# Idle products on TensorE, an earlier first weight load, and tiles 8 to 10 spread over the first steps

### What is the reference?

```python
xn = _layernorm(x, axis=-1)
qkv = xn @ w_qkv                       # w_qkv: 1024 x 3072
starts = jnp.arange(0, L - KS + 1, ST) # windows of KS = 4 rows, stride ST = 2
...                                    # softmax over each window, 8 heads
out = out.at[:, idx.reshape(-1), :].add(y.reshape(B, N * KS, C))   # y = o @ w_out + b_out
...
h = jnp.square(jax.nn.relu(jnp.einsum('bsd,fd->bsf', xn, W_fc)))
y = jnp.einsum('bsf,df->bsd', h, W_proj)
...                                    # 5 spiking steps on y, mean -> g = silu(.)
x = x + s * g
```

### What does the change do?

TensorE gets products of the identity with a constant, whose result is not used, 48 ahead of the transposes of tile 0 and 8 behind each of tiles 0 to 3. The first weight piece is issued when x tile 0 has landed and no longer when tile 2 has; x tiles 4 and 5 follow weight piece 2 (before: 3), tiles 6 and 7 piece 3 (before: 4); w_out is issued once x tile 8 has landed. The norm work of tiles 8 to 10, which stood in step 0 behind its softmax, is divided: tile 8 and the statistics of 9 ahead of step 0, the rest in the rhythm of the later steps.

```diff
@@ tensor_engine
+        def keep_warm(n):
+            for _ in range(n):
+                E.matmul(pS[:, 0:256], eye, A["cb"][:, 0:256], start=True, stop=True)
+
         E.wait_ge(d_c, 32)
+        keep_warm(48)
         for t in range(4):
             turn_xn_tile(t)
+            keep_warm(8)
@@ scalar_engine
             evacuate(g)
             if n in (15, 17, 19, 21):
                 rstd(4 + (n - 15) // 2)
+        rstd(8)
         for i in range(NA):
             if i in EARLY:
                 exps(i)
@@
             if i not in EARLY:
                 evacuate(BEFORE[i][0])
+                if i == 0:
+                    rstd(9)
                 exps(i)
             for n, g in enumerate(BEFORE[i][0 if i in EARLY else 1:]):
-                if n == 4 and 0 < i and i + 10 < NT:
+                if n == 4 and i + 10 < NT:
                     rstd(i + 10)
                 evacuate(g)
-            if i == 0:
-                rstd(8)
             take_weights(i)
-            if i == 0:
-                rstd(9)
-                rstd(10)
@@ vector_engine
         take_xn(7)
+        statistics(8)
+        normalise(8)
+        statistics(9)
         E.wait_ge(d_c, 32)
         for i in range(NA):
             compact(i)
@@
             spread(i)
-            if i == 0:
-                statistics(8)
-                normalise(8)
-                statistics(9)
-                normalise(9)
-                statistics(10)
             for kind, _s, fc in BEFORE[i]:
                 if kind == "fc":
                     square(fc)
-            if 1 <= i and i + 10 < NT:
+            if i + 10 < NT:
                 statistics(i + 10)
-            if 1 <= i and i + 9 < NT:
+            if i + 9 < NT:
                 normalise(i + 9)
@@ sync_engine
         for t in range(4, 8):
             if t % 2 == 0:
-                E.wait_ge(d_w[3 + (t - 4) // 2], 16)
+                E.wait_ge(d_w[2 + (t - 4) // 2], 16)
             load_x(t)
@@ gpsimd_engine
-        E.wait_ge(d_x0[2], 16)
+        E.wait_ge(d_x0[0], 16)
         for n in range(6):
             E.dma_start(wq3[:, :, 512 * n: 512 * (n + 1)], src[:, :, 512 * n: 512 * (n + 1)]).then_inc(d_w[n], 16)
+        E.wait_ge(d_x[0], 16)
         E.dma_start(A["wo"][:].rearrange("p (k c) -> p k c", k=8),
                     wout_d.rearrange("(k p) c -> p k c", p=128)).then_inc(d_wo, 16)
```

### Where does the old version spend its time?

The page is one execution under the profiler, slowest core; times in us unless marked ns, Lnnn a source line. Parts: engine busy times, 40 slices in busy tenths (PEclk is TensorE's granted clock), DMA queues, the critical chain, the costliest instruction groups (busy, mean ns, idle before and its releaser), DMA issues.

```text
span 1445.7 us, 20363 instructions; the slowest of 8 cores (1440.5 to 1445.7 us)
## 1 busy us (share of the span) xinstructions
PE 1396.9 (97%) x7208; PEld 663.6 (46%) x7208; DVE 687.4 (48%) x1201; ACT 391.7 (27%) x659; POOL 32.8 (2%) x47
## 2 busy tenths in 40 slices
PE   4789999999999999999999999999999999999997
PEld 2345545554554555444444444444444444444443
DVE  2165565665664456264255255255246246245245
ACT  2234333334333333202202302302302301301310
POOL 1000000000000010000000000000000000000000
PEclk9899999999999999999999999999999999999998
DMA  8985543444343356322013013013012012112102
GB/s 148 197 205 120 118 105 88 110 88 117 76 90 75 105 158 198 111 86 90 1 73 102 1 66 109 1 66 109 1 66 90 20 61 81 35 37 74 37 19 84
DMA packets 51137, 123.58 MB, mean 85 GB/s; under 512 B 3680, under 2 KB 18144, under 8 KB 50016
## 3 DMA queue, kind: packets, MB, share of 16 engines
q1 hardware_dynamic: 32944, 84.54, 17.0%
q0 software_dynamic: 18096, 37.75, 14.4%
HBM read 113.89 MB, written 46.14 MB: 111 GB/s over the span
## 4 chain that ended last, share of the span: by engine, by line
PE 93%; DMA 4%; DVE 2%; issue 1%; POOL 0%; ACT 0%; SPq 0%; DVEq 0%; ACTq 0%; POOLq 0%
PE pD L287 31%; PE pO L387 15%; PE pS L387 15%; PE pD L269 13%; PE pD L278 8%; PE pD L296 8%; DMA wq<-w_qkv 3%; PE pT L330 1%; PE pS L319 1%; PE pO L341 1%; PE pT L308 1%; DMA xs<-x 1%; DVE xnT L540 0%; POOL wq L783 0%; DVE acc L670 0%
## 5 line engine op out<-in xcount | busy, mean ns | idle before, releaser
L611 DVE TENSOR_TENSOR hsb<-hrl 128x512 bf16<-128x512 bf16 x256 | 108.2, 425 | 292.1 <-ACT hrl L410 292.1
L410 ACT ACTIVATE hrl<-pD 128x512 bf16<-128x512 f32 x256 | 152.8, 597 | 347.5 <-PE pD L287 339.6
L269 PE MATMUL pD<-xnT,wq 128*128 128x512 bf16 x1024 | 227.8, 381 | 5.1 <-DMA wq<-w_qkv 3.4
L287 PE MATMUL pD<-xnc,fcA 128*128 128x512 bf16 x1024 | 223.1, 379 | 0.0
L287 PE MATMUL pD<-xnc,fcB 128*128 128x512 bf16 x1024 | 222.3, 379 | 0.0
L269 PEld LDWEIGHTS pD<-xnT,wq 128*128 128x128 bf16 x1024 | 100.4, 98 | 127.8 <-issue 8.7
L287 PEld LDWEIGHTS pD<-xnc,fcB 128*128 128x128 bf16 x1024 | 100.2, 98 | 120.8
L287 PEld LDWEIGHTS pD<-xnc,fcA 128*128 128x128 bf16 x1024 | 99.9, 98 | 119.7
L278 PE MATMUL pD<-wq,xnT 128*128 128x512 bf16 x528 | 121.6, 383 | 9.2 <-DMA wq<-w_qkv 8.0
L492 ACT ACTIVATE gsb<-acc 128x1024 bf16<-128x1024 bf16 x32 | 33.7, 1054 | 336.6 <-DVE acc L670 336.6
L387 PE MATMUL pO<-prB,hsb 128*128 128x512 bf16 x512 | 116.1, 379 | 0.0
(11 more groups left out here) (62 smaller groups left out, 873.5 us busy)
## 6 DMA issues: line engine op xcount, KB each, us to landing
xi<-x SPq DMA_DIRECT2D x32, 512.0 KB, 4.4
out<-xi SPq DMA_DIRECT2D x32, 512.0 KB, 3.0
xt<-x SPq DMA_DIRECT2D x24, 512.0 KB, 3.6
xn_sc<-xnT SPq DMA_DIRECT2D x8, 1024.0 KB, 6.1
st_sc<-stt SPq DMA_DIRECT2D x32, 256.0 KB, 2.3
wpr_sc<-w_projT POOLq DMA_DIRECT2D x16, 512.0 KB, 5.3
xnc<-xn_sc SPq DMA_DIRECT2D x8, 1024.0 KB, 6.6
sti<-st_sc SPq DMA_DIRECT2D x32, 256.0 KB, 4.5
```

The source lines that it names most:

```text
L269: mm = E.matmul(bank[:], A["wq"][:, base: base + 128], xnT[:, kc, c0: c0 + 512], start=(kc == 0), stop=(kc == 7))
L287: mm = E.matmul(bank[:], A["fcA" if part < 16 else "fcB"][:, w0: w0 + 128], A["xnc"][:, x0: x0 + 512], start=(kc == 0), stop=(kc == 7))
L410: E.activation(dst, pD[n % 3][:], AF.Relu if kind == "fc" else AF.Copy).then_inc(a_d, 1)
L611: E.tensor_tensor(A["hsb"][:, c0: c0 + 512], hr, hr, ALU.mult).then_inc(v_h, 1)
```

### What were the times without the change?

| | us |
|---|---|
| median of 3 runs | 1447.33 |
| profiled execution, own time | 1447.39 |
| its span (slowest core; the 8 cores: 1440.5 to 1445.7) | 1445.7 |
| TensorE busy with products | 1396.9 (97%) |
| VectorE busy | 687.4 (48%) |
| ScalarE busy | 391.7 (27%) |
| GpSimd busy | 32.8 (2%) |

### Did it help?

The kernel needs nearly the same time, 0.25% less.

| | before | after |
|---|---|---|
| median, us | 1447.76 | 1443.59 |
| ratio, 95% interval | | 0.9975 (0.9966 to 0.9983) |
| profiled execution, own time, us | 1447.39 | 1443.84 |
| its span, slowest core, us | 1445.7 | 1442.1 |
| mean span of the 8 cores, us | 1443.8 | 1440.5 |

The medians are of 9 runs each; those of before hold the three of the first table. The kernel is 0.25% faster; the interval allows 0.17% to 0.34%, or 2.5 to 4.9 us. Some executions fall into a slower state (here one of the nine before, 1616.58 us): the medians of this document hold them, the ratios and intervals leave them out, and without it the median before is 1447.66.

A forecast was written before the change was run, and what follows sets the result against it. TensorE (busy 97% of the span) bounds the kernel, but waits for the last weight piece. Earlier weights 3.5 us, idle products nothing, tiles 8 to 10 about 0: 1447.33 - 3.5 = 1443.8 us, range 1440.5 to 1446.8.

The forecast's parts named there:

- What sets the end: First value tile: TensorE waits 8.04 us for the last weight piece, then is nearly always busy; arrival at 64.1 falls 3.5 us.
- The idle products: First 128 products, 29.60 us: an early clock wins under 2 us, which flows into the 8 us wait; worth nothing at the end.
- The side estimate: Start of the kernel: products before the transposes end near 13 us, delaying nothing not hidden behind the first weight piece.
- The last wait: Wait for the last weight piece: stays long, so the clock probably falls again, eight products taking 3.57 us against 1.8.
- The rival of the prediction here: At the last weight piece: a wait short enough to keep the clock up gives another 2 to 3 us; no separate chance.
- Tiles 8 to 10: Steps 0 and 1: softmax back about 4.3 us, bank wait about 2 us, step 1's 1.76 us wait goes; net about 0.
- The order of the loads: Weight stream: x tiles 4 to 7 only change places; bytes transferred ahead of the last piece stay the same.
- The way to a slower kernel: First softmax waits for late tile 9: block costs 5 us, start wins 3.5, giving 1448.8 us; slower had chance 0.07.

### Why was the prediction right?

The kernel became 4.2 us faster (1447.76 to 1443.59 us by the medians, 3.6 us by the ratio of 0.9975) because the first weight piece is issued behind x tile 0 instead of tile 2, 4.07 us earlier on the slowest cores and 3.7 us as a mean over the cores. That one line alone, put into the old kernel, gave a ratio of 0.9977 (0.9968 to 0.9986); the whole change without it gave 1.0001 (0.9992 to 1.0011). It fills a hole between x tiles and weights in which the DMA engines stood nearly idle, about 4 us wide on the slowest core before: the first bytes of the weights move only some 2 to 3 us behind their issue, and now x tiles load during that time. The forecast was 1443.8 us with this reason. That it came within 0.2 us is in part luck: it started from 1447.33, the median of three runs, and took 3.5 us off.

- **What sets the end.** The prediction said that TensorE waits for the last of six weight pieces and is nearly always busy afterwards, so that the end follows that arrival. Right: the piece is used 4.13 us earlier on the slowest core (64.11 to 59.98), 3.6 us as a mean over the cores, and the mean span fell by 3.3 us. The forecast took 3.5: an issue 3.9 us earlier (measured 4.07, mean 3.7), less a little for the x tiles that load beside it. The time from the issue to the first use of the last piece stayed at 51 us as a mean (50.8 before, 51.0 after), so that the loss was 0.1 us. The prediction did not name the idle DMA engines as the place that the time came from.
- **The idle products.** Held to be worth nothing, because what they win flows into a later wait. Right: they take about 2 us from the first 128 products (29.60 to 27.7 us), and without them the kernel measured 1443.93 instead of 1443.59. The side estimate that the products before the transposes end near 13 us holds for some cores only: on the slowest the first 48 ran from 4.70 and ended at 11.6, on two others they ended at 12.6 and the first transposes followed without a gap. The prediction also reckoned 28.9 us for 128 fast products, eight times the 3.61 that sixteen take. That is too much, since each 3.61 holds the tail of its last product; start to start sixteen take 3.45 (77.83 to 81.28), so 128 take 27.6, which is what was seen.
- **The last wait.** This step failed, without harm to the sum. The wait was said to stay long, so that the clock falls again. The clock did fall, and on the slowest core eight products again took 3.57 us; but the wait did not stay long. x tiles 4 to 7, moved one piece forward, delay piece 4 (the first of the two pieces for v), and the one wait of 8.04 us became two of 4.58 and 1.78. The eight products between the two already took 3.57 us, with a granted clock of 0.61 from 50 to 60 us, so the clock had fallen in the first wait. The rival of the prediction here, a last wait short enough to keep the clock up, failed on the whole for that reason: the stretch behind the last piece stayed at 17.2 us as a mean (17.1 before). It came true on one core of the run with the old place of the norm work, where the last eight products took 1.89 us behind a wait of 2.58 and the stretch 14.98. Its price was sized well: with products kept running through both waits that stretch became 2.2 us shorter (17.17 to 14.98; forecast 2 to 3), though the median fell by only 1.0 us, to 1442.62. The Trainium skill, "TensorE: Matmul & The Clock Gate", section "Part 1: The HAM clock gate", gives two levels of the clock, 1.2 and 2.4 GHz, and says that activity releases the slower one; by that page keeping products running holds the upper level. The trace agrees: the stretch with products in its waits had a granted clock of 1.00.
- **Tiles 8 to 10.** Forecast: the softmax of step 0 moves back by about 4.3 us, the fifth product group waits about 2 us for a bank, tile 8's transposes come 2 us later, the old wait of 1.76 us in step 1 goes, net about 0. Measured: the softmax moved back by 4.7 us against the products of step 0; a wait of 2.21 us; transposes 14.99 us behind the start of step 0 instead of 12.93; no wait there in step 1; the stretch over both steps 26.68 us before and 26.69 after on the slowest cores, 26.6 and 26.9 as means. With the norm work in its old place the kernel took 1443.68 us.
- **The order of the loads.** Said only to change places ahead of the last piece. Right for the last piece (59.20 us with the old order, 58.98 with the new, as means), and with the old order the changed kernel took 1444.29 us. The prediction overlooked that piece 4, for which TensorE waits separately, comes later: its products start at 50.1 us with the old order and at 53.4 with the new, as means.
- **The way to a slower kernel.** Tile 9 landing late would have held the softmax. It did not: VectorE took its statistics at 80.78 us, straight behind the work on tile 8, and waited for no load.

Open: whether the parts other than the earlier weights add up to half a microsecond or so. The kernel with the earlier weights alone took 1445.07 us, with a mean span of 1441.2, against 1443.59 and 1440.5 with everything. That hints at it, but the intervals of the ratios don't carry it, and the mean span of the kernel before differs by as much (0.6 us) between two timings.

### What carries over to other kernels?

Ahead of a stretch in which a full stream of transfers sets the pace, look for slices in which the DMA engines are idle. Here it took 51 us from the issue of the stream to the first use of its last piece, whatever was changed, so issuing it 3.7 us earlier (mean of the cores) took 3.3 us off the mean span, while 2 us of faster work in front of the stream's last arrival moved the median by 0.3 us, which is within the noise. When a block of queued work is moved ahead of another block on an engine that works in order, a wait may only change its place: add up the whole stretch over both places before counting the wait that vanishes. And when a wait is cut into shorter ones, look at the granted clock of the whole stretch, not at the last wait alone.

### What did the runs show of the hardware?

- TensorE's clock can fall behind short waits too. In the changed kernel and its variants with the spread norm work, step 0 has a wait of 2.21 us that follows 7.1 us of gapless products. On 7 of the 40 cores traced, in four of five kernels, the sixteen products behind it took 5.30 us; on one core of the changed kernel the granted clock was 0.72 between 84 and 87 us. The other cores kept 3.61 us behind the same wait.
- The cores of one execution differ by several microseconds in the same transfers: before, the last piece was first used at 60.10 us on the earliest core and at 64.11 on the latest, after at 57.73 and 60.07. About half of that lay in the issue (10.49 to 12.71 us before), the rest in the transfers (49.6 to 51.7 us). Means over the eight cores (62.59 and 58.98) make a shift of 4 us readable where two single cores may not.
- The first weight load on GpSimd's queue (float32 cast to bf16 on the way) moved its first bytes 1.7 to 3.6 us after its issue, core by core, in the kernel before, and 2.3 to 3.1 us in the changed one. The DMA engines stand idle for that long if nothing else is under way: on the slowest core before, the issue came at 12.40 us, and from 12.6 to 15.6 nothing moved.
